# Router and experts of a mixture layer in one block, and a context load in four parts

## The edit

The router's function is gone; its instructions stand in the experts' block. TensorE computes the gate and up products of unit 0, then the router's products (into bank 4, which the first down products use later), then the gate and up products of unit 1. ScalarE squares the tokens ahead of its first Gelu and computes the router's exponential between the Gelus of units 0 and 1. VectorE ranks the logits after the hidden product of unit 0 and makes `mix` after that of unit 1. TensorE's wait for the down weights (`linear_loaded`) moves from the start of the block to the first down products. The context is loaded by four transfers of 256 KB with a semaphore each, in place of one of 1024 KB.

```diff
@@ cross_attention_0
         @block.tensor
         def _(pe):
-            pe.wait_ge(k.ctx_loaded, 16)
             for b in range(B):
+                pe.wait_ge(k.ctx_loaded[b], 16)
                 for e in range(KT):
@@ moe_experts_0, GpSimd
         def _(pool):
+            pool.wait_ge(square_done, TILES)
+            nc.gpsimd.tensor_scalar(mean2[:], mean2[:], 1.0 / C, 1e-6, ALU.mult, ALU.add).then_inc(pool_step, 1)
+            pool.wait_ge(pool_step, 1)
+            nc.gpsimd.tensor_tensor(inv[:], mean2[:], k.neghalf[:, 0:TILES], ALU.pow).then_inc(pool_step, 1)
+            pool.wait_ge(pool_step, 2)
+            nc.gpsimd.tensor_scalar(inv[:], inv[:], float(C) ** -0.5, None, ALU.mult).then_inc(inv_ready, 1)
             moments.factors(pool)
@@ moe_experts_0, TensorE
             pe.wait_ge(k.gate_loaded, 16)
-            pe.wait_ge(k.linear_loaded, 16)
+
+            def route():
+                pe.wait_ge(router_ready, KT)
+                for i in range(TILES):
+                    for c in range(KT):
+                        last = nc.tensor.matmul(k.ps[:, 4, i * E0:(i + 1) * E0], k.xT[:, c, i * P:(i + 1) * P],
+                                                router[:, c, :], start=c == 0, stop=c == KT - 1)
+                last.then_inc(logits_done, 1)
...
                 pe.wait_ge(hidden_ready, HT * (u + 1))
+                if u == 0:
+                    pe.wait_ge(k.linear_loaded, 16)
+                    pe.wait_ge(logits_read, 1)
...
             for u in range(UNITS + 1):
                 if u < UNITS:
                     gate_up(u)
+                if u == 0:
+                    route()
                 if u:
                     down(u - 1)
@@ moe_experts_0, ScalarE
+            for i in range(TILES):
+                if i:
+                    act.wait_ge(square_done, i)
+                nc.scalar.activation(square[:], k.xn[:, i, :], ACT.Square, accum_out=mean2[:, i:i + 1]).then_inc(square_done, 1)
             for u in range(UNITS):
+                if u == 1:
+                    act.wait_ge(shifted, 1)
+                    nc.scalar.activation(prob[:], prob[:], ACT.Exp).then_inc(exp_ready, 1)
@@ moe_experts_0, VectorE (choose is the router's ranking up to `before`, mix the rest of it)
             for u in range(UNITS + 1):
                 if u < UNITS:
                     hidden(u)
+                if u == 0:
+                    choose()
+                if u == 1:
+                    mix()
+                    dve.wait_ge(mix_ready, 1)
                 if u:
                     add(u - 1)
@@ the loads of the layernorm ln1
-                load(sp, k.ctx[:], tokens(d["ctx"]), k.ctx_loaded)
+                for b in range(B):
+                    load(sp, k.ctx[:, 2 * b:2 * b + 2], tokens(d["ctx"])[:, 2 * b:2 * b + 2], k.ctx_loaded[b])
@@
             layernorm(nc, k, "ln2")
-            moe_router_0(nc, k)
             moe_experts_0(nc, k, later_weights)
```

More of the change, by code:

```diff
@@ L189, with moe_experts_0 @@
 E0, H0 = 8, 256
-def moe_router_0(nc, k):
+def moe_experts_0(nc, k, loads):
     with ExitStack() as ctx:
-        sem = lambda n: k.semaphore(f"mr_{n}")
-        sb = lambda n, s: ctx.enter_context(nc.sbuf_tensor(f"mr_{n}", s, F32))
+        sem = lambda n: k.semaphore(f"me_{n}")
+        sb = lambda n, s: ctx.enter_context(nc.sbuf_tensor(f"me_{n}", s, F32))
         router = sb("router", [P, KT, E0])
@@ L201, in moe_router_0 @@
         above, tied = sb("above", [P, TILES, E0, E0]), sb("tied", [P, TILES, E0, E0])
[L202 to L274, removed]
@@ L277, in moe_experts_0 @@
[L277 to L281, removed]
+        router_ready, square_done, inv_ready, logits_done = sem("router_s"), sem("square_s"), sem("inv_s"), sem("logits_s")
+        step, logits_read, shifted, exp_ready = Steps(sem("vector_step")), sem("logits_read"), sem("shifted"), sem("exp")
+        pool_step, mix_ready = sem("pool_step"), sem("mix_s")
@@ L350, in _, with choose @@
         def _(dve):
+            def choose():
+                dve.wait_ge(logits_done, 1)
+                dve.wait_ge(inv_ready, 1)
+                per_token = lambda v: v[:].unsqueeze(2).broadcast_to([P, TILES, E0])
+                nc.vector.tensor_tensor(logits[:], k.ps[:, 4, 0:TILES * E0].rearrange("p (i e) -> p i e", i=TILES),
+                                        per_token(inv), ALU.mult).then_inc(logits_read, 1)
+                dve.wait_ge(logits_read, 1)
+                nc.vector.tensor_reduce(top[:], logits[:], AX.X, ALU.max).then_inc(step.sem, step.one())
+                mine = logits[:].unsqueeze(3).broadcast_to([P, TILES, E0, E0])
+                other = logits[:].unsqueeze(2).broadcast_to([P, TILES, E0, E0])
+                nc.vector.tensor_tensor(above[:], other, mine, ALU.is_gt).then_inc(step.sem, step.one())
+                nc.vector.tensor_tensor(tied[:], other, mine, ALU.is_equal).then_inc(step.sem, step.one())
+                dve.wait_ge(step.sem, step.n)
+                nc.vector.tensor_tensor(prob[:], logits[:], per_token(top), ALU.subtract).then_inc(shifted, 1)
+                nc.vector.tensor_tensor(tied[:], tied[:], k.lower[:].rearrange("p (e j) -> p e j", e=E0).unsqueeze(1)
+                                        .broadcast_to([P, TILES, E0, E0]), ALU.mult).then_inc(step.sem, step.one())
+                dve.wait_ge(step.sem, step.n)
+                nc.vector.tensor_tensor(above[:], above[:], tied[:], ALU.add).then_inc(step.sem, step.one())
+                dve.wait_ge(step.sem, step.n)
+                nc.vector.tensor_reduce(before[:], above[:], AX.X, ALU.add).then_inc(step.sem, step.one())
+                dve.wait_ge(step.sem, step.n)
@@ new lines, in mix @@
+            def mix():
+                per_token = lambda v: v[:].unsqueeze(2).broadcast_to([P, TILES, E0])
+                dve.wait_ge(exp_ready, 1)
+                nc.vector.scalar_tensor_tensor(out=k.mix[:], in0=before[:], scalar=1.5, in1=prob[:],
+                                               op0=ALU.is_lt, op1=ALU.mult).then_inc(step.sem, step.one())
+                dve.wait_ge(step.sem, step.n)
+                nc.vector.tensor_reduce(total[:], k.mix[:], AX.X, ALU.add).then_inc(step.sem, step.one())
+                dve.wait_ge(step.sem, step.n)
+                nc.vector.reciprocal(total[:], total[:]).then_inc(step.sem, step.one())
+                dve.wait_ge(step.sem, step.n)
+                nc.vector.tensor_tensor(k.mix[:], k.mix[:], per_token(total), ALU.mult).then_inc(step.sem, step.one())
+                dve.wait_ge(step.sem, step.n)
+                nc.vector.tensor_tensor(k.mix[:], k.mix[:], k.escale[:].unsqueeze(1).broadcast_to([P, TILES, E0]),
+                                        ALU.mult).then_inc(mix_ready, 1)
@@ L351, in hidden @@
+            for s in (k.router_loaded, k.rscale_loaded, k.escale_loaded, k.lower_loaded):
+                dve.wait_ge(s, 16)
+            for c in range(KT):
+                nc.vector.tensor_scalar(router[:, c, :], k.router[:, c, :], k.rscale[:, c:c + 1], None,
+                                        ALU.mult).then_inc(router_ready, 1)
             def hidden(u):
@@ L825, in _ @@
         def _(act):
-            act.wait_ge(k.ctx_loaded, 16)
+            for loaded in k.ctx_loaded:
+                act.wait_ge(loaded, 16)
             def norms(pair):
@@ L2261, in build @@
         k.wqkv, k.wo, k.rope, k.temp, k.wmask = sb("wqkv", [P, KT, 384]), sb("wo", [P, GROUP, C]), sb("rope", [P, 2, 3, 8]), sb("temp", [P, H1]), sb("wmask", [P, BANK])
-        (k.ctx_loaded, k.ctxT_loaded, k.diag_loaded, k.router_loaded, k.rscale_loaded, k.escale_loaded, k.lower_loaded, k.gate_loaded, k.linear_loaded,
+        k.ctx_loaded = [sem(f"ctx_loaded{b}") for b in range(B)]
+        (k.ctxT_loaded, k.diag_loaded, k.router_loaded, k.rscale_loaded, k.escale_loaded, k.lower_loaded, k.gate_loaded, k.linear_loaded,
          k.wqkv_loaded, k.wo_loaded, k.rope_loaded, k.temp_loaded, k.wmask_loaded, k.rw1_loaded, k.rb1_loaded, k.we1_loaded, k.be1_loaded) = (
-            sem(n + "_loaded") for n in ("ctx", "ctxT", "diag", "router", "rscale", "escale", "lower", "gate", "linear",
+            sem(n + "_loaded") for n in ("ctxT", "diag", "router", "rscale", "escale", "lower", "gate", "linear",
                                          "wqkv", "wo1", "rope", "temp", "wmask", "rw1", "rb1", "we1", "be1"))
```

## The program it belongs to

```python
x = x + _L0_attn_ref(_layernorm(x), ...)
x = x + _L0_xattn_ref(_layernorm(x), ctx_2048, ctx_2048)
x = x + _L0_ffn_ref(_layernorm(x), ...)
x = x + _L1_attn_ref(_layernorm(x), ...)
x = x + _L1_xattn_ref(_layernorm(x), ctx_2048, ctx_2048)
x = x + _L1_ffn_ref(_layernorm(x), ...)

def _L0_xattn_ref(q, k, v):
    scaled = jnp.einsum('bsd,bse->bde', q, k) * scale
    attn = jax.nn.softmax(scaled, axis=1)
    return jnp.einsum('bde,bse->bsd', attn, v)

def _L0_ffn_ref(x, router_logits, gating_einsum, linear, per_expert_scale, router_scale):
    # E = 8 experts, 2 chosen for each token, hidden width H = 256
    router_input = x * rsqrt(mean(x * x) + 1e-06) * rsqrt(F) * router_scale
    logits = jnp.einsum('gsd,de->gse', router_input, router_logits)
    probs = jax.nn.softmax(logits, axis=-1)
    _, choices = jax.lax.approx_max_k(logits, k=2)
    indicator = one_hot(choices, E).sum(axis=-2)
    weights = probs / jnp.sum(indicator * probs, axis=-1, keepdims=True)
    activation = gelu(x @ w_gate[e]) * (x @ w_up[e])
    out = sum over the chosen e of weights[e] * per_expert_scale[e] * (activation @ linear[e])
```

## Baseline

| | |
|---|---|
| time, median of 3 runs | 1629.58 us (1629.48 to 1631.48) |
| the profiled execution's own time | 1635.06 us |
| its span | 1633.3 us |
| TensorE products (PE) busy | 1433.3 us, 88% |
| VectorE (DVE) busy | 1027.8 us, 63% |
| ScalarE (ACT) busy | 648.2 us, 40% |
| GpSimd (POOL) busy | 463.4 us, 28% |
| mean granted TensorE clock | 0.928 |
| gate load, issue to landing | 4096 KB, 15.8 us |
| context load, issue to landing | 1024 KB, 5.7 us |

### One profiled run, no edit

How to read it: one execution, slowest core, us unless ns; L and a number is a source line. 1 busy time by engine, 2 the same in 40 slices (tenths; PEclk the granted TensorE clock), 3 DMA queues, 4 the chain that set the end, 5 groups by cost and what they waited for, 6 DMA issues and landing times. The chain is left out here.

```text
span 1633.3 us, 25315 instructions
## 1 busy us (share of the span) xinstructions
PE 1433.3 (88%) x9884; PEld 995.2 (61%) x9884; DVE 1027.8 (63%) x1811; ACT 648.2 (40%) x1268; POOL 463.4 (28%) x779
## 2 busy tenths in 40 slices
PE   6896999999999999999999996689996585767876
PEld 4553777777777777777777774545554483455532
DVE  5895567766677667766776554432335634959995
ACT  2452645455445554454545541211111322626430
POOL 0362652816627348075281101100001220000000
PEclk9997999999999999999999998789998666888989
DMA  3434222032212231223203000530000000000000
GB/s 113 143 120 151 74 93 75 20 113 67 76 47 71 93 88 45 75 74 93 71 24 111 1 8 0 207 138 0 1 1 8 14 1 1 1 1 0 0 1 26
DMA packets 107366, 91.72 MB, mean 56 GB/s; under 512 B 85872, under 2 KB 92528, under 8 KB 104176
## 3 DMA queue, kind: packets, MB, share of 16 engines
q1 hardware_dynamic: 107248, 90.11, 17.8%
HBM read 69.62 MB, written 20.47 MB: 55 GB/s over the span
## 5 line engine op out<-in xcount | busy, mean ns | idle before, releaser
L1663 PE MATMUL ps<-xT,wf 128*128 128x512 f32 x640 | 310.8, 609 | 15.5 <-PEq L1221 8.3
L1114 DVE SCALAR_TENSOR_TENSOR hd_vT<-ps,wf,hd_vT 128x510 f32<-128x510 f32 (+2 forms) x192 | 142.9, 746 | 87.4 <-ACT hd_vT L1922 82.9
L1663 PEld LDWEIGHTS ps<-xT,wf 128*128 128x128 f32 x640 | 112.2, 193 | 113.3 <-issue 100.7
L2057 DVE SCALAR_TENSOR_TENSOR hd_bp<-ps,w,hd_E 128x512 f32<-128x512 f32 (+1 forms) x256 | 138.6, 608 | 24.4 <-issue 24.4
L1748 PE MATMUL ps<-hd_wo,hd_gT 128*128 128x256 f32 x512 | 127.0, 392 | 7.1 <-DVE x L2109 6.9
L1114 DVE SCALAR_TENSOR_TENSOR hd_kq<-ps,wf,hd_kq 128x510 f32<-128x510 f32 (+2 forms) x96 | 71.6, 746 | 95.6 <-ACT hd_kq L1916 93.4
L2109 DVE SCALAR_TENSOR_TENSOR x<-ps,hd_inv,x 128x256 f32<-128x256 f32 x256 | 105.8, 475 | 37.2 <-PE ps L1748 27.5
L1212 POOL TENSOR_TENSOR h_inv_inv<-h_inv_inv,h_inv_prod 128x31 f32<-128x31 f32 (+15 forms) x217 | 117.1, 540 | 17.0
L314 PE MATMUL ps<-xT,gate 128*128 128x512 f32 x256 | 115.4, 605 | 5.7 <-PEq L194 5.7
L1748 PEld LDWEIGHTS ps<-hd_wo,hd_gT 128*128 128x128 f32 x512 | 95.5, 194 | 27.7 <-DVE x L2109 8.7
L1209 POOL TENSOR_TENSOR h_inv_prod<-h_inv_low,h_inv_inv 128x31 f32<-128x31 f32 (+15 forms) x217 | 106.0, 489 | 17.5
(11 more groups left out here) (282 smaller groups left out, 2928.9 us busy)
## 6 DMA issues: line engine op xcount, KB each, us to landing
hd_cbc<-crow_d SPq DMA_DIRECT2D x16, 1024.0 KB, 5.4
wf<-in_wf SPq DMA_DIRECT2D x16, 646.0 KB, 4.5
kT_d<-ks_kc SPq DMA_DIRECT2D x16, 512.0 KB, 2.7
hd_kq<-kT_d SPq DMA_DIRECT2D x16, 512.0 KB, 6.0
hd_Z<-invT_d SPq DMA_DIRECT2D x64, 64.0 KB, 3.1
hd_wo<-in_wo SPq DMA_DIRECT2D x16, 256.0 KB, 2.7
gate<-in_gate SPq DMA_DIRECT2D x1, 4096.0 KB, 15.8
h_inv_gram<-gram_d SPq DMA_DIRECT2D x28, 128.0 KB, 3.3
```

Source lines behind the costliest of these rows:

```text
L1114: done(n, nc.vector.scalar_tensor_tensor(out=acc[:, :, back:T], in0=raw[:, :, 0:T - back], scalar=taps[:, TAPS - 1 - back:TAPS - back], in ...
L1663: last = nc.tensor.matmul(k.ps[:, g, :], wf[e][:, at:at + P], k.xT[:, c, g * BANK:(g + 1) * BANK], start=c == 0, stop=c == KT - 1)
L2057: last = nc.vector.scalar_tensor_tensor(out=out[:, b, v], in0=k.ps[:, bank + c, 0:2 * n].rearrange("p (n t) -> p n t", n=2), scalar=col(k. ...
```

## Timing with the edit

Run time stayed within half a per cent, down by 0.49%.

| | before | after |
|---|---|---|
| time, median of 20 runs each | 1635.19 us (1629.48 to 1640.15) | 1626.99 us (1622.42 to 1630.64) |
| ratio to before | 1 | 0.9951, 95% interval 0.9940 to 0.9962 |
| span of the profiled execution | 1633.3 us | 1623.4 us |
| TensorE products busy | 1433.3 us | 1434.2 us |
| mean granted TensorE clock | 0.928 | 0.928 |

The change makes the kernel faster by 0.49%, about 8.0 us (0.0049 x 1635.19). The level of the kernel before is 1635.2 us over 20 runs and not the 1629.58 us of the first three.

The account below looks back on a forecast made before the run. The prediction took TensorE to bound the expert block once it runs, with a chain of dependent steps ahead of it. Terms -9.2 - 0.8 + 1.35 = -8.65 us gave 1629.6 - 8.65 = 1620.9 us, range 1617.2 to 1625.0.

Parts of the forecast that it names:

- Where the time was expected to come from: Experts' block: first gates start some 12.3 us earlier, router's products give back 3.1 us, the clock saves perhaps 0.8 us.
- The ranking and the table loads hidden: Experts' block: the 5.7 us ranking and the table exchange lie under second gate unit and first down products, no TensorE wait.
- The router's products at full clock: Between the two gate units: router's products estimated at 3.1 us, half of the 6.2 us at the clock of 0.50.
- The fall of the clock behind the eight-column products: Counter-case in the experts' block: router at 6.2 us, second gate unit and down products at 0.50; about 1632 us, slower 0.03.
- The context's split: Cross-attention's start: three more issues at 0.45 us on SyncE push the block's end by 1.35 us; earlier first quarter gains nothing.
- the starting level of 1629.6 us: Whole kernel before the change: time taken as 1629.6 us, to which the forecast change of -8.65 us was added.

## Review

### Why the prediction was right about the change and wrong about the time

**Main cause.** The kernel became faster by 8.0 us of 1635.2 (ratio 0.9951, interval 0.9940 to 0.9962) because TensorE no longer stands through the router's ranking before it may start the experts' first products. Before, 29.37 us lay between the start of the router's block and the first down product of the experts; after, 19.39 us, 9.98 us less. Of these, 5.74 us are the wait for the ranking and the change of blocks, 0.60 us the wait for the scaled router weights at the start, 2.68 us the router's products at the higher clock (6.17 against 3.49 us), and 0.96 us a shorter low-clock stretch in the first two gate units. The experts behind that took 144.48 us from their first down product to the start of the last ones in both kernels, so that nothing of it was given back there. With the context's split undone and only the merge kept, this stretch was 19.10 us: the merge alone does it.

**Where the time was expected to come from: right, the sum partly by errors that cancel.** The prediction said that the gates start some 12.3 us earlier, that 3.1 us of router's products come back between them, and that the low-clock stretch costs some 0.8 us less, together 10.0 us. Measured was 9.98. The single terms: the gates start 0.02 us behind the block's first ScalarE row instead of 12.53 us behind it; the router's products take 3.49 us; the two gate units take 15.88 us instead of 16.84. So the three terms were 12.51, 3.49 and 0.96 us. The prediction also read the 5.7 us between the scaled logits' start (1061.42) and the first gate product as ranking alone; VectorE was through at 1066.67, and the last 0.46 us are the change of blocks. The merge removes both, so that nothing hangs on it here.

**The ranking and the table loads hidden: right.** TensorE ran without a gap from the first gate past the first down products. ScalarE's two further table loads of 1.28 us each held up no product. The Trainium skill, in "ScalarE: Activation LUTs", section "What ACT_TABLE_LOAD costs", puts each change of set at about 2.66 us, of which about 1.38 us are a drain. This trace differs: the load starts 0.02 us after the exponential's end (1067.69 + 0.26 against 1067.97) and the next Gelu starts 0.01 us after the load's end (1067.97 + 1.28 against 1069.26), so that 1.28 us is all that was paid.

**The router's products at full clock: right, and worth 3.7 us.** Set ahead of the first gates instead, in the same block, they met the clock of 0.50, took 6.82 us, and waited 0.72 us for the scaled weights. The stretch from the start of the router's part to the first down product grew from 19.39 to 23.04 us, and the ratio to the kernel before was 0.9983 (0.9967 to 0.9998). So of the 10.0 us some 3.7 come from where the products stand, and some 6.3 from the ranking off TensorE's way.

**The fall of the clock behind the eight-column products: it happened, but in another's place.** The prediction named as its strongest counter-case that they bring the clock down, at 5 us for each consequence. In the changed kernel's trace the clock was low at the start of the first gate unit (8.93 us) and full in the second (6.95 us). With the context loaded whole, and again with the other loads later, the first unit was at full clock (6.94 us) and the second, behind the router's products, had the low stretch (8.65 us). One low stretch came in each of the three traces, never two; it cost 2.0 or 1.7 us, and the router's products took 3.49 us in all three. The Trainium skill says in "TensorE: Matmul & The Clock Gate", section "What's actually happening", that the point at which the clock changes differs between runs of one kernel. These traces are of different kernels with the same TensorE instructions in this block; the move of the low stretch is in line with that sentence, and they don't test it.

**The context's split: right in sign and mechanism, its size too large.** The prediction charged 1.35 us for three more issues on SyncE, since the block's end waits for the issuing. It took that from a trace in which the context's landing (1026.8) and the end of the issuing (1026.78) fell together, and didn't weigh the landing as the cause; the experiments had to show it. In the five traces in which all loads are issued in the block before, the first product of cross-attention started 0.44 to 0.45 us after the last issue's end, with one, four and sixteen context transfers, and with four and sixteen the whole context had landed at least 0.6 us ahead of it. With sixteen it started 5.3 us later and the kernel was slower than before, ratio 1.0027 (1.0010 to 1.0044). With seven of the eleven issues moved to the next block it started 3.03 us after the first issue instead of 6.80. But the net price of the split in four was smaller than the term: 6.80 and 6.62 us in the two traces with four parts, 6.15 and 5.88 us in the two with one, so 0.47 to 0.92 us. The issues behind a large transfer took longer than those behind small ones, and I had taken them as fixed. The Trainium skill's "Perfetto Trace Analysis", section "What 'DMA-bound' means", reads the issuing engine's own track as the making of descriptors, not as data movement. The traces agree: in the kernel before, the issue of the gate weights took 0.44 us there, and their 4096 KB landed 15.8 us after its start.

**The predicted time: wrong, by the level it was counted from.** The forecast was 1629.6 - 8.65 = 1620.9 us with a range of 1617.2 to 1625.0; the median was 1626.99. The forecast change of -8.65 us stands against -8.2 us between the medians (-8.0 by the ratio). The failed step is the first term of the sum, the starting level of 1629.6 us, and with it the width of the range: the three runs known beforehand lay within 2 us (1629.48 to 1631.48), while 20 runs of the same kernel lay between 1629.48 and 1640.15 us with a median of 1635.19, 5.6 us above that term. I took the three for the level and gave the range only the uncertainty of the change. The profiled execution's 1635.06 us, known beforehand as well, lay outside the three and was passed over. From 1635.19 the same sum gives 1626.5 us. That the change itself came out so near is partly luck: the changed stages became 9.66 us shorter, 1.0 us more than the sum, and the whole time fell by 1.5 us less than they did.

Part of the spread in level lies in code that is the same, and goes with TensorE's granted clock. Ahead of the changed part the six kernels took 1019.25 to 1021.42 us, behind it 393.96 to 398.66 us; behind it the same products took 274.5 us at a mean clock of 0.81 in the kernel before and 284.4 us at 0.78 with the router's products first, and the other engines' busy times were equal within 0.11 us. Of 24 further runs of the kernel before, the seven with a mean clock of 0.925 or less had a median of 1638.2 us, the seventeen with 0.928 or more one of 1633.3 us.

**What stays open.** By its events the changed part became 9.66 us shorter in the two profiled executions (0.65 more, then 0.33 and 9.98 less), the median time 8.2 us. The unchanged code behind it took 1.58 us longer in the changed kernel's trace, with TensorE's clock at 0.79 there instead of 0.81. The other versions with the merge fell short likewise: beside the kernel before, their changed stages were 10.8 us shorter with the context whole, 13.7 with seven loads moved and 6.1 with the router's products first, and the medians 8.5, 11.2 and 1.9. Whether a merged kernel meets a lower clock behind the change as a rule, or by chance of these executions, one trace of each kernel can't say, and it wasn't tried.

### What to carry to other kernels

A short, dependent stage (small products, then a ranking) should not stand between two stages that don't need each other: start the long products first, put the small ones behind a busy unit where they run at the full clock, and let the ranking end where its result is first used. A load that is split to land sooner gained nothing here while the consumer's block started only after the issuing engine was through all its loads, and may be of use once they are out of the way; find out which of landing, issuing and computing ends last before splitting, and move issues out of the block rather than add some. And forecast a change as a difference: the level needs more runs than three, or a range that holds the spread between them.

### What the runs showed of the hardware that was not expected

The issue of a load on SyncE is not of fixed length. The issue of the router's weights, of 8 KB, took 1.67 and 1.16 us where the context had been one transfer of 1 MB, 0.82 and 0.78 us where it was four, and 0.58 us where it was sixteen. The seven issues behind the context took 5.26 and 4.99 us, 4.37 and 4.19 us, and 3.51 us. Moved to the next block behind four parts, the seven took 4.33 us, and there the long one was not the router's (0.58 us) but that of the experts' scales (1.23 us). That the longer ones wait for room behind the large transfers is a guess that no run here tested.

Eight-column products are not cheap for their size. The trace shows each float32 product of the kernel as two; 32 such took 3.49 us at the full clock, 109 ns each, and 6.82 us at the clock of 0.50, 213 ns each, while one of 512 columns took 434 ns at full clock (6.94 us for 16): a sixty-fourth of the columns in a quarter of the time.
